# Softmax sums inverted once per unit and applied to the attention output, in a cross-attention block on one core

## The chip, the cores and the metric

The kernel runs on one core of one Trainium2 chip. The metric is the device time of one launch in microseconds (us). Inputs and outputs lie in HBM in float32.

## The reference, cut to what matters

Two batches of 512 rows with 160 features, a context of 154 rows with 256 features. First a layer of cross attention with 20 heads of 8 features (called L0 here, with an extra branch over the last 4 context rows), then a block with self attention, cross attention and a gated feed-forward layer, each behind a layer norm. The change is in L0's last step and in the self attention:

```python
# L0, end: text_out and ip_out are (B, S, 160)
out = text_out + ip_out
out = out @ W_out + b_out + residual
# self attention: 20 heads of 64, N = 512 rows per batch
n = layer_norm(x)
q, k, v = heads(n @ wq), heads(n @ wk), heads(n @ wv)
sim = einsum('bhid,bhjd->bhij', q, k) * 64 ** -0.5
attn = softmax(sim, axis=-1)
out = einsum('bhij,bhjd->bhid', attn, v)
x = x + merge(out) @ wo + bo
```

## The kernel before

The program writes one instruction list for each engine; semaphores order them. TensorE (PE) does matmuls and transposes, VectorE (DVE) and ScalarE (ACT) read its banks, GpSimd (POOL) works on SBUF alone, SyncE (SP) issues all transfers.

**L0** is 40 steps k (`for k in range(STEPS0)`), 20 for each batch. PE makes scores, transposes the exponentials (`turn0`, `turn_tail0`) and mixes them with the values (`mix0`). Side work ("turns", named in `AT_L0`) goes through bank 5: `put(name)` on PE, `after_turn(name)` on ACT and DVE. After step 19 batch 0 has a tail: `tail_sums`, `tail_text`, `tail_norms`, `tail_scale`, `tail_fused`, `tail_max`, `tail_shift`, `tail_exp`, `tail_masks`, `tail_masked` on DVE, POOL and ACT, the turns T_m_0 and T_t_0 (transposes of the 128 and the 32 last columns of the text part TX, line 1486), F_0 (transposes of the 80 columns of the other branch, line 1491), and x_0_0, x_0_1 (the product with W_out, three matmuls for each 128 rows, lines 1499 to 1501). Then come the first layer norm (`norm_stats`, `norm_var`, `norm_refine`, `norm_apply` at line 1019 on DVE, `norm_root` and `norm_tails` on ACT) and the turns n1_m_0, n1_t_0, k_0, q_0. Batch 1 has the same tail inside the self attention (`AT_SELF`). ACT takes `norm_tails(1, 0)` in its step 34, ahead of the copy PT0t that PE needs next.

**Self attention** is 80 steps z. A unit u is a batch and a pair of heads, four steps j = 0 to 3 of 128 query rows each; z = 4u + j. In step z the engines do, in this order:

- PE: `turn1(z-5)`: 8 transposes of exponentials into banks 3 and 4 (line 1605); `scores1(z)`: 6 matmuls (line 1592) into two of three banks, slot s = 2z + h in bank s % 3; `mix1(z-6)`: line 1620, both heads into bank 5, over four steps; then the turns of the step's end through banks 6 and 7: k and q of the next unit (j = 0, 1), in even units v (j = 2, 3), and the output projection o of unit u - 2 (j = 2, 3, line 1437).
- DVE: `inverse1(z-1)`: the reciprocal of the two sums (line 1128), and one head's 128x512 exponentials scaled by it (line 1131); `evac1(z-5)`: copy of bank 4 (line 1137); `max1(z)`: two reductions over a score bank (line 1144); the turns of the end: kL (line 1071) or qL (line 1081), for which DVE waits for ACT's copy kH or qH, and X additions (line 1025).
- ACT: `evac1(z-5)`: copy of bank 3; `exp1(z)`: two exponentials with their sums (line 773); `out1`, in steps 4u + 9: copy of bank 5 to oT; the turns of the end: kH, qH, vS.
- POOL: `normalise1(z)`: the other head's exponentials scaled (line 507), then in some steps splits of weights (lines 454 to 460), parts of batch 1's tail (`tail_text` is line 527) and bias additions.
- SP: weights for two units at a time (`load_raw`, `load_out`), each behind semaphores of POOL or PE.

PE takes the first transposes of a unit only when all 8 scalings are done (lines 1599, 1600). `mix1` of a new unit waits until oT has been copied (line 1615). Behind step 82 come the cross attention (lines 794, 1144 ff. as max2, 1634, 1659) and the feed-forward layer, which the change does not touch.

Of the kernel before, what the change touches and what calls it, by code (L numbers as in the profile page):

```python
# [27 lines left out]
RHT = TXTAIL + D0 + NIP  # L28
ST = 2 + D0 + NIP + NIP
# [23 lines left out]
AT_SELF = {8: ("T_m_1",), 9: ("T_t_1",), 16: ("F_1",), 17: ("x_1_0",), 20: ("x_1_1",), 28: ("n1_m_1",),  # L53
           29: ("n1_t_1",), 56: ("n2_m_0",), 57: ("n2_t_0",), 76: ("K_0",), 77: ("Q_0",), 78: ("V_0",)}
# [50 lines left out]
def cross_attention_block_kernel(nc, A, out):  # L105
# [6 lines left out]
    with ExitStack() as stack:  # L112
# [28 lines left out]
        wo0, wo0t = sb("wo0", [P, C]), sb("wo0t", [CT, C])  # L141
        VW0 = sb("VW0", [4 * HEADS, B, C])
# [31 lines left out]
        VB0 = sb0("VB0", [4 * HEADS, B, C])  # L174
        VT0, VT0t = sb0("VT0", [P, B, 4 * HEADS]), sb0("VT0t", [CT, B, 4 * HEADS])
# [11 lines left out]
        sb("pad_a", [P, 1900])  # L187
# [98 lines left out]
        den_ready, norm_ready, scaled_ready = sem("den_ready"), sem("norm_ready"), sem("scaled_ready")  # L286
# [6 lines left out]
        ff_out, x_final, stored = sem("ff_out"), sem("x_final"), sem("stored")  # L293

# [17 lines left out]
        def _(sp):  # L312
# [14 lines left out]
            sp.dma_start(wo0t[:, :], A["L0_xattn_W_out"][P:C, :]).then_inc(loaded_w0, 16)  # L327
            for k in range(3):
# [33 lines left out]
            for m in range(DUOS):  # L362
                sp.wait_ge(w_split, 12 * m) if m else None
                load_raw(("q", "k", "v"), "a1", m, raw_in)
                if m >= 1:
                    if m >= 3:
                        ready(sp, f"o_{2 * m - 5}_1")
                    load_out("a1", m - 1)
            load_kv2(0)
            load_kv2(1)  # L370
            sp.wait_ge(w_split, 12 * DUOS)
            load_raw(("q",), "a2", 0, rawx_in)
            sp.wait_ge(wx_split, 4)
            load_raw(("q",), "a2", 1, rawx_in)
            ready(sp, f"o_{UNITS - 5}_1")
            load_out("a1", DUOS - 1)
# [24 lines left out]
        def _(pool):  # L401
# [122 lines left out]
            def tail_text(b):  # L524

                pool.wait_ge(tail_ready, 4 * b + 1)
                pool.tensor_tensor(TX[:, :, :, :], sta[:, b * QT:(b + 1) * QT, :, 2:2 + D0], wide(h2, D0), ALU.mult)\
                    .then_inc(tx_ready, 1)
# [13 lines left out]
            def tail_masked(b):  # L542
                pool.wait_ge(tail_ready, 4 * b + 4)
                pool.tensor_tensor(f1[:, :, :, :], f2[:, :, :, :], wide(h3, NIP), ALU.mult).then_inc(fn_ready, 1)
# [3 lines left out]
            for k in range(STEPS0):  # L548
# [13 lines left out]
                if k == 20:  # L562
                    tail_text(0)
                if k == 24:
                    tail_fused(0)
                if k == 26:
                    tail_shift(0)
                if k == 28:
# [3 lines left out]
            for z in range(STEPS1):  # L572
                normalise1(z)
# [37 lines left out]
        def _(act):  # L611
# [80 lines left out]
            def after_turn(name):  # L692
# [18 lines left out]
                elif kind == "0VW":  # L711
                    copy(VW0[:, :, :], ready(act, name)[0:4 * HEADS, 0:2 * C].rearrange("p (b c) -> p b c", b=B))\
                        .then_inc(freed_act, 1)
                elif kind == "T" and at[0] == "m":
                    if at[1] == "1":
                        act.wait_ge(nl_ready, 2)
                    copy(nTm[:, :], ready(act, name)).then_inc(freed_act, 1)
                elif kind == "T":
                    copy(nTt[0:CT, :], ready(act, name)[0:CT, :]).then_inc(freed_act, 1)
                elif kind == "F":  # L720
                    copy(FT[:, :], ready(act, name)[0:4 * HEADS, :]).then_inc(freed_act, 1)
# [26 lines left out]
            for k in range(STEPS0):  # L748
# [4 lines left out]
                if k == 21:  # L753
                    tail_root(0)
                if k == 27:
                    tail_exp(0)
                if k == 33:
# [8 lines left out]
            def exp1(z):  # L766
                u, j = divmod(z, 4)
                if j == 0 and u >= 2:
                    act.wait_ge(t1_made, 8 * u - 8)
                for h in range(2):  # L770
                    s = 2 * z + h
                    act.wait_ge(max_made, s + 1)
                    act.activation(pr[:, u % 2, h, j, :], bank[s % 3], ACT.Exp, bias=nmax[:, u % 2, h, j:j + 1],  # L773
# [41 lines left out]
            for z in range(CROSS_AT + LAST2):  # L815
# [14 lines left out]
                if z >= 9 and z % 4 == 1 and z < STEPS1 + 9:  # L830
                    out1((z - 9) // 4)
# [39 lines left out]
        def _(dve):  # L871
# [226 lines left out]
            for k in range(STEPS0):  # L1098
# [5 lines left out]
                if k == 20:  # L1104
                    tail_sums(0)
                if k == 22:
                    tail_norms(0)
                if k == 23:
                    tail_scale(0)
                if k == 25:  # L1110
# [649 lines left out]
```

## Time and profile before

| what | us |
|---|---|
| median of 3 runs (735.78 to 740.23) | 735.99 |
| the profiled execution's own time | 738.25 |
| its span, first to last instruction | 736.5 |

One execution is profiled. The span is cut into stretches in us from its start. Busy time of PE includes the ends of pipelined matmuls; "PEld" is its weight load. A wait is given with the instruction that ended it.

### The profile page before, as it was taken

How to read it: one execution, taken by the hardware profiler on the slowest of the kernel's cores; microseconds unless marked ns; L12 is line 12 of the kernel's file. 1: busy time of each engine (PE TensorE's matmuls, PEld its weight loads, DVE VectorE, ACT ScalarE, POOL GpSimd, SP SyncE). 2: the span in 40 equal slices, each digit the busy share in tenths (PEclk: the TensorE clock that was granted, in tenths of full speed). 3: DMA queues.
4: the chain of work that ended last, by engine and by line, in shares of the span. 5: the costliest groups of instructions: out<-in, count | busy, mean ns of one | idle time of the engine just before them, and what ended most of it. 6: DMA issues, size and time to landing. Idle time of an engine off the chain costs nothing.

```text
span 736.5 us, 13831 instructions
## 1 busy us (share of the span) xinstructions
PE 687.0 (93%) x4596; PEld 500.5 (68%) x4596; DVE 512.7 (70%) x1447; ACT 426.4 (58%) x1388; POOL 338.0 (46%) x416
## 2 busy tenths in 40 slices
PE   6899999777899998999999899999999999999997
PEld 4698998754555655656565555565787788777785
DVE  4786797857877687677787867675576656766552
ACT  5687896645555555556566555564555555555541
POOL 2110052326757474656657475552444545555300
PEclk9999999999999999899999999999999999999999
DMA  3100011010101010101010120000511111110001
GB/s 100 20 1 2 12 29 49 1 48 1 39 0 49 0 48 1 47 0 48 10 38 10 39 67 14 21 1 10 135 53 51 51 51 53 51 51 10 1 1 36
DMA packets 31540, 22.99 MB, mean 31 GB/s; under 512 B 7186, under 2 KB 31246, under 8 KB 31470
## 3 DMA queue, kind: packets, MB, share of 16 engines
q1 hardware_dynamic: 31470, 22.10, 11.1%
q8 instruction: 38, 0.62, 0.4%
q14 instruction: 32, 0.26, 0.1%
HBM read 21.43 MB, written 0.66 MB: 30 GB/s over the span
## 4 chain that ended last, share of the span: by engine, by line
PE 53%; DVE 21%; ACT 17%; issue 6%; POOL 3%; SPq 0%; DMA 0%; DVEq 0%; ACTq 0%; POOLq 0%
ACT pr L773 10%; PE bank L1418 6%; DVE nmax L1144 5%; DVE pT L1137 4%; PE bank L1437 4%; PE bank L1634 4%; PE bank L1592 3%; PE bank L1665 3%; PE bank L1605 3%; PE bank L1659 3%; PE bank L1620 2%; PE bank L1395 2%; PE bank L1549 2%; ACT P L794 2%; PE bank L1422 2%
## 5 line engine op out<-in xcount | busy, mean ns | idle before, releaser
L507 POOL TENSOR_SCALAR pr<-pr,rden 128x512 f32<-128x512 f32 x80 | 147.1, 1839 | 144.3 <-DVE rden L1128 144.1
L773 ACT ACTIVATE pr<-bank,nmax 128x512 f32<-128x512 f32 x160 | 108.6, 684 | 145.3 <-DVE nmax L1144 145.3
L1144 DVE TENSOR_REDUCE nmax<-bank 128x1 f32<-128x512 f32 x160 | 102.4, 682 | 2.0 <-PE bank L1592 1.3
L794 ACT ACTIVATE P<-bank,nmax 128x154 f32<-128x154 f32 x160 | 60.2, 389 | 70.3 <-DVE nmax L1161 70.3
L1605 PE MATMUL bank<-ident,pr 128*128 128x128 f32 x640 | 85.4, 275 | 8.3 <-DVE pT L1137 4.1
L512 POOL TENSOR_TENSOR P<-P,rden 128x616 f32<-128x616 f32 x40 | 48.7, 1216 | 96.6 <-DVE rden L1149 96.6
L1620 PE MATMUL bank<-pT,vS 128*64 128x512 f32 x320 | 87.2, 623 | 1.6 <-ACT oT L613 1.4
L1605 PEld LDWEIGHTS bank<-ident,pr 128*128 128x128 f32 x640 | 74.4, 142 | 18.8 <-POOL pr L507 7.7
L1418 PE MATMUL bank<-GV,PT 128*128 128x162 f32 x320 | 61.6, 315 | 0.3 <-DVE sta L959 0.3
L658 ACT ACTIVATE P<-bank,nmax 128x150 f32<-128x150 f32 x160 | 59.8, 400 | 2.7 <-DVE sta L945 2.6
L1081 DVE SCALAR_TENSOR_TENSOR qL<-bank,qH 128x512 fp32r<-128x512 f32 x40 | 27.7, 692 | 47.9 <-ACT qH L613 47.9
L1025 DVE TENSOR_TENSOR X<-X,bank 128x320 f32<-128x320 f32 x84 | 40.5, 482 | 28.5 <-PE bank L1437 23.3
L442 POOL COPY P0t<-P 128x128 f32<-128x128 f32 x40 | 11.8, 294 | 104.8 <-ACT P L658 104.7
L1437 PE MATMUL bank<-w_o,oT 128*128 128x160 f32 x320 | 59.4, 308 | 0.1
L1437 PEld LDWEIGHTS bank<-w_o,oT 128*128 128x128 f32 x320 | 46.6, 192 | 17.6 <-issue 10.7
L1137 DVE COPY pT<-bank 128x512 f32<-128x512 f32 x80 | 54.7, 684 | 4.3 <-PE bank L1605 4.2
L1592 PE MATMUL bank<-kH,qH 64*128 64x512 f32 x160 | 40.2, 499 | 15.9 <-ACT pr L773 14.6
L613 ACT ACTIVATE pT<-bank 128x512 f32<-128x512 f32 x80 | 48.1, 601 | 10.2 <-PE bank L1605 10.2
L954 DVE CUSTOM_DVE_ANT_0 P<-bank,P 128x150 f32<-128x150 f32 x160 | 43.5, 309 | 14.5 <-PE bank L1422 11.8
L1418 PEld LDWEIGHTS bank<-GV,PT 128*128 128x128 f32 x320 | 48.1, 194 | 4.2 <-issue 1.8
L1131 DVE TENSOR_SCALAR pr<-pr,rden 128x512 f32<-128x512 f32 x80 | 43.5, 544 | 2.8
L1161 DVE TENSOR_REDUCE nmax<-bank 128x2 f32<-128x308 f32 x80 | 34.4, 472 | 3.3 <-PE bank L1634 2.6
(268 smaller groups left out, 1640.8 us busy)
## 6 DMA issues: line engine op xcount, KB each, us to landing
w_o<-in_L_xattn_a_wo SPq DMA_DIRECT2D x20, 160.0 KB, 2.3
raw_q<-in_L_xattn_a_wq SPq DMA_DIRECT2D x20, 128.0 KB, 2.0
wkx<-in_L_xattn_a_wk SPq DMA_DIRECT2D x10, 256.0 KB, 2.8
wvx<-in_L_xattn_a_wv SPq DMA_DIRECT2D x10, 256.0 KB, 3.2
rawt_q<-in_L_xattn_a_wq SPq DMA_DIRECT2D x60, 32.0 KB, 1.9
raw_k<-in_L_xattn_a_wk SPq DMA_DIRECT2D x10, 128.0 KB, 2.1
raw_v<-in_L_xattn_a_wv SPq DMA_DIRECT2D x10, 128.0 KB, 2.1
rawt_k<-in_L_xattn_a_wk SPq DMA_DIRECT2D x30, 32.0 KB, 1.8
```

The source lines that it names most:

```text
L507: pool.tensor_scalar(p, p, rden[:, u % 2, 0, j:j + 1], None, ALU.mult).then_inc(norm_ready, 1)
L512: pool.tensor_tensor(p, p, rden2[:, w % 3, :].rearrange("p (i o) -> p i o", o=1).broadcast_to([P, 4, T]), ALU.mult).then_inc(norm2_ready, 1)
L658: ins = act.activation(P0[:, k % 5, j, 0:TT], (bank01, bank23)[k % 2][:, j // 2, j % 2 * T:j % 2 * T + TT], ACT.Exp, bias=nmax0[:, k % 5, ...
L773: act.activation(pr[:, u % 2, h, j, :], bank[s % 3], ACT.Exp, bias=nmax[:, u % 2, h, j:j + 1], accum_out=den[:, u % 2, h, j:j + 1]).then_i ...
L794: ins = act.activation(P2[:, w % 3, i, 0:T], bank[s % 3][:, j * T:(j + 1) * T], ACT.Exp, bias=nmax2[:, w % 3, i:i + 1], accum_out=den2[:, ...
L1137: dve.tensor_copy(pT[:, y % 2, 1, :], bank[4]).then_inc(pt1_dve, 1)
L1144: dve.tensor_reduce(nmax[:, u % 2, h, j:j + 1], bank[s % 3], AX.X, ALU.max, negate=True)\
L1418: pe.matmul(bank67[:, k, j * RHS:(j + 1) * RHS], PT0[:, n % 2, 2 * k + j, :], GV[:, b, 4 * g + 2 * k + j, :], start=(j == 0), stop=False, ...
L1437: ins = pe.matmul(ps[:, j * C:(j + 1) * C], oT[:, unit[0] % 2, t], wo[:, unit[0] // 2 % 2, unit[0] % 2, :], start=True, stop=True)
L1592: ins = pe.matmul(bank[(2 * z + h) % 3], q[p][r, cols], k[p][r, :], start=(n == 0), stop=(n == 2))
L1605: ins = pe.transpose(bank[3 + h][:, t * P:(t + 1) * P], pr[:, u % 2, h, t, k * P:(k + 1) * P], ident[:, :])
L1620: ins = pe.matmul(bank[5][64 * h:64 * h + 64, :], vS[:, m % 2, k, lo:lo + 64], pT[:, y % 2, h, :], start=(k == 0), stop=(k == 3), skip_gro ...
```

## The change

1. Self attention's exponentials are no longer scaled. DVE takes the reciprocal of all 8 sums of a unit once, in step 4u + 4; SP writes them to HBM (128 x 2 x 4 values) and reads them back, each row of 512 broadcast to 64 partitions, into R (two transfers); DVE's new `out1`, in step 4u + 10, multiplies bank 5 by R into oT. ACT's `out1` and POOL's `normalise1` go. PE's `turn1` waits for the exponentials alone. SP's order of weight loads is written anew around `spread(u)`.
2. DVE's turns of the end of a step stand at the beginning of its next step.
3. The first three self steps use six score banks, bank s for slot s < 6.
4. L0's text columns 128 to 160 and the 80 of the other branch are put into one tile TXF of 112 columns, WV0 holds the matching rows of W_out and VW: one set of transposes and one matmul less for each 128 rows. Batch 0's tail and the first norm start one step earlier, `norm_apply` of both halves stands in step 33.

```diff
+HM = P // D0
+KF = 4 * HEADS + CT
...
-         14: ("0Vt_1",), 15: ("0Q_1_1",), 16: ("0Q_1_2",), 17: ("0Q_1_3",), 18: ("0Q_1_4",), 22: ("T_m_0",),
-         23: ("T_t_0",), 29: ("F_0",), 30: ("x_0_0",), 31: ("x_0_1",), 35: ("n1_m_0",), 36: ("n1_t_0",),
-         37: ("k_0",), 38: ("q_0",)}
-AT_SELF = {8: ("T_m_1",), 9: ("T_t_1",), 16: ("F_1",), 17: ("x_1_0",), 20: ("x_1_1",), 28: ("n1_m_1",),
+         14: ("0Vt_1",), 15: ("0Q_1_1",), 16: ("0Q_1_2",), 17: ("0Q_1_3",), 18: ("0Q_1_4",), 21: ("T_0",), 28: ("F_0",),
+         29: ("x_0_0",), 30: ("x_0_1",), 35: ("n1_m_0",), 36: ("n1_t_0",), 37: ("k_0",), 38: ("q_0",)}
+AT_SELF = {8: ("T_1",), 16: ("F_1",), 17: ("x_1_0",), 20: ("x_1_1",), 28: ("n1_m_1",), 29: ("n1_t_1",),
...
+        recips = nc.dram_tensor("recips", (2, 2, QT, P), F32).ap()
+        R = sb("R", [P, 2, S])
...
+        def score_bank(slot):
+
+            return bank[slot if slot < 6 else slot % 3]
...
+            for b in range(B):
+                sp.dma_start(WV0[4 * HEADS:KF, b, :], A["L0_xattn_W_out"][P:C, :]).then_inc(loaded_w0, 16)
...
+            def spread(u):
+
+                p = u % 2
+                sp.wait_ge(den_ready, u + 1)
+                sp.dma_start(recips[p].rearrange("h t p -> p h t"), rden[:, p, :, :], allow_slow_non_contiguous=True)\
+                    .then_inc(recips_out[p], 16)
+                sp.wait_ge(recips_out[p], 16 * (u // 2 + 1))
+                for h in range(2):
+                    sp.dma_start(R[64 * h:64 * h + 64, p, :], recips[p, h].rearrange("(a t) p -> a (t p)", a=1)
+                                 .broadcast_to([64, S])).then_inc(R_in[p], 16)
...
+            for u in range(UNITS):
+                spread(u)
+                if u % 2 and 3 <= (u + 5) // 2 < DUOS:
+                    m = (u + 5) // 2
+                    sp.wait_ge(w_split, 12 * m)
+                    load_raw(("q", "k", "v"), "a1", m, raw_in)
+                if u % 2 and 3 <= (u + 3) // 2 <= DUOS:
+                    m = (u + 3) // 2
+                    ready(sp, f"o_{2 * m - 5}_1")
+                    load_out("a1", m - 1)
...
-            def normalise1(z):
-                u, j = divmod(z, 4)
-                pool.wait_ge(den_ready, z + 1)
-                p = pr[:, u % 2, 0, j, :]
-                pool.tensor_scalar(p, p, rden[:, u % 2, 0, j:j + 1], None, ALU.mult).then_inc(norm_ready, 1)
...
-                if k == 20:
+                if k == 19:
                     tail_text(0)
...
                 if j == 0 and u >= 2:
                     act.wait_ge(t1_made, 8 * u - 8)
+                    act.wait_ge(den_ready, u - 1)
...
-            def out1(u):
-                act.wait_ge(pv1_made, 4 * u + 4)
-                copy(oT[:, u % 2, :], bank[5]).then_inc(o_ready, 1)
...
-                if k == 33:
+                if k == 32:
                     norm_root(1, 0)
...
+                if k == 32:
+                    norm_refine(1, 0)
                 if k == 33:
-                    norm_refine(1, 0)
                     norm_apply(0, 0)
-                if k == 34:
                     norm_apply(0, 1)
...
-            def inverse1(z):
-                u, j = divmod(z, 4)
-                dve.wait_ge(exp_made, 2 * z + 2)
-                dve.reciprocal(rden[:, u % 2, :, j], den[:, u % 2, :, j]).then_inc(den_ready, 1)
-                dve.wait_ge(den_ready, z + 1)
-                p = pr[:, u % 2, 1, j, :]
-                dve.tensor_scalar(p, p, rden[:, u % 2, 1, j:j + 1], None, ALU.mult).then_inc(scaled_ready, 1)
+            def inverse1(u):
+                dve.wait_ge(exp_made, 8 * u + 8)
+                dve.reciprocal(rden[:, u % 2, :, :], den[:, u % 2, :, :]).then_inc(den_ready, 1)
+
+            def out1(u):
+                dve.wait_ge(R_in[u % 2], 32 * (u // 2 + 1))
+                dve.wait_ge(pv1_made, 4 * u + 4)
+                dve.tensor_tensor(oT[:, u % 2, :], bank[5], R[:, u % 2, :], ALU.mult).then_inc(o_ready, 1)
...
-                if 1 <= z <= STEPS1:
-                    inverse1(z - 1)
+                if z >= 1:
+                    for name in turns1(z - 1)[2]:
+                        after_turn(name)
+                if z >= 10 and z % 4 == 2 and z < STEPS1 + 10:
+                    out1((z - 10) // 4)
+                if z % 4 == 0 and 4 <= z <= STEPS1:
+                    inverse1(z // 4 - 1)
...
-                for name in end:
-                    after_turn(name)
...
-            pe.wait_ge(loaded_w0, 16 * 4)
+            pe.wait_ge(loaded_w0, 16 * 6)
...
-                        pe.matmul(o, nTt[0:CT, t], wo0t[:, :], start=False, stop=False)
-                        ins = pe.matmul(o, FT[:, t], VW0[:, b, :], start=False, stop=True)
+                        ins = pe.matmul(o, FT[:, t], WV0[:, b, :], start=False, stop=True)
...
-                if z >= 1:
-                    pe.wait_ge(exp_made, 2 * z - 1)
+                if z >= 3:
+                    pe.wait_ge(exp_made, 2 * z - 1 if z > 3 else 2)
...
-                    pe.wait_ge(norm_ready, 4 * u + 4)
-                    pe.wait_ge(scaled_ready, 4 * u + 4)
+                    pe.wait_ge(exp_made, 8 * u + 8)
```

## Rows read from the trace of the kernel before

**Rows 1.** Busy time of each engine by stage: PE, PEld, DVE, ACT, POOL, then clock, DMA.
```profile
27.00:157.00 130.00, 122.52 (x874) 111.71 (x872) 98.41 (x521) 96.20 (x410) 32.23 (x69) 0.99 0.07 20
157.00:190.00 33.00, 24.27 (x139) 14.45 (x140) 23.20 (x44) 17.20 (x45) 19.75 (x18) 1.00 0.00 0
190.00:505.00 315.00, 297.69 (x1774) 183.28 (x1774) 235.86 (x488) 180.43 (x446) 189.59 (x175) 0.99 0.09 26
```

**Rows 2.** Exponentials on ACT, timeline, 160 in all: the first of steps 0, 8 and 79.
```profile
158.66 0.69 ACT L773 ACTIVATE pr<-bank,nmax 128x512 f32<-128x512 f32 x1 [4.19 <-DVE nmax L1144]
189.69 0.69 ACT L773 ACTIVATE pr<-bank,nmax 128x512 f32<-128x512 f32 x1 [2.87 <-DVE nmax L1144]
...
501.35 0.69 ACT L773 ACTIVATE pr<-bank,nmax 128x512 f32<-128x512 f32 x1 [1.46 <-DVE nmax L1144]
```

**Rows 3.** The chain that ended last, in order of time, once round in steps 64 and 65.
```profile
441.66 0.69 DVE kL L1071
...
442.86 0.68 DVE pT L1137
443.55 0.61 DVE nmax L1144
...
444.18 0.62 ACT pr L773
...
444.86 0.77 ACT pr L773 x2
445.63 0.49 ACT oT L613
446.11 0.50 ACT qH L613
...
446.63 0.69 DVE qL L1081
```

**Rows 4.** PE's timeline: starts of mixes, three stretches without a wait between them.
```profile
312.96 1.08 PE L1620 MATMUL bank<-pT,vS 128*64 128x512 f32 x4
...
317.44 1.08 PE L1620 MATMUL bank<-pT,vS 128*64 128x512 f32 x4
...
467.46 1.08 PE L1620 MATMUL bank<-pT,vS 128*64 128x512 f32 x4
...
470.98 1.08 PE L1620 MATMUL bank<-pT,vS 128*64 128x512 f32 x4
...
474.90 1.08 PE L1620 MATMUL bank<-pT,vS 128*64 128x512 f32 x4
```

**Rows 5.** DMA issues, KB each, median us to landing.
```profile
b1col<-in_L_xattn_ff_b SPq DMA_DIRECT2D x1, 5.0 KB, 5.0
brow<-in_L_xattn_a_bo SPq DMA_DIRECT2D x2, 80.0 KB, 3.5
```

**Rows 6.** PE's timeline in L0: a plain step, one with T_m_0, x_0_0, and n1_m_0 behind its wait.
```profile
94.68 0.53 PE L1387 MATMUL bank<-KB,QT 128*128 128x308 f32 x2
...
97.06 0.53 PE L1387 MATMUL bank<-KB,QT 128*128 128x308 f32 x2
...
99.91 0.53 PE L1387 MATMUL bank<-KB,QT 128*128 128x308 f32 x2
...
119.45 0.53 PE L1500 MATMUL bank<-wo0t,nTt 32*128 32x160 f32 x2
119.91 0.54 PE L1501 MATMUL bank<-VW,FT 80*128 80x160 f32 x2
...
138.87 0.91 PE L1507 MATMUL bank<-ident,XN 128*128 128x128 f32 x4 [2.76 <-ACT PT0t L613]
```

**Rows 7.** Busy time behind that wait (columns as in rows 1).
```profile
140.00:144.00 4.00, 4.00 (x25) 4.00 (x24) 2.49 (x12) 2.61 (x11) 1.65 (x3) 0.68 0.00 0
```

**Rows 8.** The chain that ended last, in step 7 (start, us, what).
```profile
186.82 1.28 POOL TX L527
```

**Rows 9.** PE's timeline at the end of the self attention.
```profile
505.01 1.09 PE L1605 MATMUL bank<-ident,pr 128*128 128x128 f32 x8 [1.24 <-POOL pr L507]
```

More of the change, by code:

```diff
@@ L49 @@
          7: ("0Q_0_4",), 8: ("0VB",), 9: ("0qm",), 10: ("0VT",), 11: ("0Q_1_0",), 12: ("0VW",), 13: ("0V_1",),
[3 rows of a table removed]
[L53 to L54 removed]
[2 rows of a table added]
+AT_SELF = {8: ("T_1",), 16: ("F_1",), 17: ("x_1_0",), 20: ("x_1_1",), 28: ("n1_m_1",), 29: ("n1_t_1",),
+           56: ("n2_m_0",), 57: ("n2_t_0",), 76: ("K_0",), 77: ("Q_0",), 78: ("V_0",)}
 AT_CROSS = {10: ("n2_m_1",), 11: ("n2_t_1",), 30: ("n3_m_0",), 31: ("n3_t_0",)}
@@ L285, in cross_attention_block_kernel @@
         s_made, max_made, exp_made, hi_made = sem("s_made"), sem("max_made"), sem("exp_made"), sem("hi_made")
-        den_ready, norm_ready, scaled_ready = sem("den_ready"), sem("norm_ready"), sem("scaled_ready")
+        den_ready = sem("den_ready")
+        recips_out, R_in = [[sem(f"{n}_{p}") for p in range(2)] for n in ("recips_out", "R_in")]
         t1_made, pt1_act, pt1_dve, pv1_made = sem("t1_made"), sem("pt1_act"), sem("pt1_dve"), sem("pv1_made")
@@ L361, in _ @@
             freed(sp, "0Vt_1")
-            for m in range(DUOS):
+            def spread(u):
[7 more added lines that the diff above has]
+                                 .broadcast_to([64, S])).then_inc(R_in[p], 16)
+            for m in range(3):
                 sp.wait_ge(w_split, 12 * m) if m else None
@@ L365, in _ @@
                 if m >= 1:
-                    if m >= 3:
-                        ready(sp, f"o_{2 * m - 5}_1")
                     load_out("a1", m - 1)
[L369 to L376, printed above, removed]
+            for u in range(UNITS):
[8 more added lines that the diff above has]
+                    load_out("a1", m - 1)
+                if u == 15:
+                    load_kv2(0)
+                    load_kv2(1)
+                    sp.wait_ge(w_split, 12 * DUOS)
+                    load_raw(("q",), "a2", 0, rawx_in)
+                if u == 17:
+                    sp.wait_ge(wx_split, 4)
+                    load_raw(("q",), "a2", 1, rawx_in)
             ready(sp, f"o_{UNITS - 3}_1")
@@ L711, in after_turn @@
                 elif kind == "0VW":
-                    copy(VW0[:, :, :], ready(act, name)[0:4 * HEADS, 0:2 * C].rearrange("p (b c) -> p b c", b=B))\
+                    copy(WV0[0:4 * HEADS, :, :], ready(act, name)[0:4 * HEADS, 0:2 * C].rearrange("p (b c) -> p b c", b=B))\
                         .then_inc(freed_act, 1)
-                elif kind == "T" and at[0] == "m":
-                    if at[1] == "1":
+                elif kind == "T":
+                    if at[0] == "1":
                         act.wait_ge(nl_ready, 2)
                     copy(nTm[:, :], ready(act, name)).then_inc(freed_act, 1)
-                elif kind == "T":
-                    copy(nTt[0:CT, :], ready(act, name)[0:CT, :]).then_inc(freed_act, 1)
                 elif kind == "F":
-                    copy(FT[:, :], ready(act, name)[0:4 * HEADS, :]).then_inc(freed_act, 1)
+                    copy(FT[:, :], ready(act, name)[0:KF, :]).then_inc(freed_act, 1)
                 elif kind in ("n1", "n2", "n3"):
@@ L772, in exp1 @@
                     act.wait_ge(max_made, s + 1)
-                    act.activation(pr[:, u % 2, h, j, :], bank[s % 3], ACT.Exp, bias=nmax[:, u % 2, h, j:j + 1],
+                    act.activation(pr[:, u % 2, h, j, :], score_bank(s), ACT.Exp, bias=nmax[:, u % 2, h, j:j + 1],
                                    accum_out=den[:, u % 2, h, j:j + 1]).then_inc(exp_made, 1)
@@ L829, in _ @@
                     exp2(w)
-                if z >= 9 and z % 4 == 1 and z < STEPS1 + 9:
-                    out1((z - 9) // 4)
                 for name in middle:
@@ L1143, in max1 @@
                     dve.wait_ge(s_made, s + 1)
-                    dve.tensor_reduce(nmax[:, u % 2, h, j:j + 1], bank[s % 3], AX.X, ALU.max, negate=True)\
+                    dve.tensor_reduce(nmax[:, u % 2, h, j:j + 1], score_bank(s), AX.X, ALU.max, negate=True)\
                         .then_inc(max_made, 1)
@@ L1482, in put @@
                 elif kind == "T":
-                    b, cols = int(at[1]), slice(0, P) if at[0] == "m" else slice(P, C)
-                    pe.wait_ge(tx_ready, b + 1)
+                    pe.wait_ge(tx_ready, int(at[0]) + 1)
                     for t in range(QT):
-                        ins = pe.transpose(ps[0:cols.stop - cols.start, t * P:(t + 1) * P],
-                                           TX[:, t, :, :].rearrange("p h d -> p (h d)")[:, cols], ident[:, :])
+                        ins = pe.transpose(ps[:, t * P:(t + 1) * P], TX[:, t, :, :].rearrange("p h d -> p (h d)"),
+                                           ident[:, :])
                 elif kind == "F":
@@ L1591, in scores1 @@
                         r = slice(64 * h, 64 * h + 64)
-                        ins = pe.matmul(bank[(2 * z + h) % 3], q[p][r, cols], k[p][r, :], start=(n == 0), stop=(n == 2))
+                        ins = pe.matmul(score_bank(2 * z + h), q[p][r, cols], k[p][r, :], start=(n == 0), stop=(n == 2))
                         if n == 2:
```

47 lines of the change are left out of this document (24 added, 23 removed).

## The prediction

> **What bounds the kernel now.** I read the busy times by stage first. PE is the fullest engine in all three stretches [rows 1]: 122.5 of 130 us in L0, 24.3 of 33 at the start of the self attention, 297.7 of 315 in its body. But busy PE counts the ends of pipelined matmuls, so I measured steps by the starts of ACT's exponentials instead: step 0 at 158.66, step 8 at 189.69, step 79 at 501.35 [rows 2]. The 71 steps from 8 to 79 take 311.7 us, 4.39 each. The chain of waits shows why this is more than PE needs. In a step with a k or q turn it does not run over PE at all: from the end of kL (442.35) DVE takes 0.51 us for the reciprocal and the start of the scaling, copies pT (0.68), reduces (0.61), ACT takes 0.62 and 0.77 for its two exponentials, copies oT (0.49) and qH (0.50), and DVE is at qL, 4.97 us after it began kL [rows 3]. PE's own need is read where it did not wait, from mix to mix: 3.92 us for a step with k or q (470.98 to 474.90), 3.52 with o alone (467.46 to 470.98), 4.48 with v and o (312.96 to 317.44) [rows 4]. So k and q steps are bound by the round DVE, ACT, DVE, the v steps by PE, and the stage alternates between them.
>
> **The change part by part.**
>
> *Scaling goes.* DVE loses 80 reciprocals and scalings, POOL all of its scalings. On DVE's round that is the 0.51 us between kL and pT in every step, and DVE no longer waits for ACT's exponentials of the step before. In step 4u + 1 ACT's copy of oT (0.49) leaves the round too. What is left for kL to qL is 0.69 + 0.68 + 0.61 + 0.62 + 0.77 + 0.50 + about 0.1 of gaps = 3.98 us [rows 3], against PE's 3.92 [rows 4]: the two nearly meet, and PE becomes the bound, since the round starts every unit with slack from the o steps.
>
> *Added.* One reciprocal of 8 values in a unit (taken as a 0.16 us row would be, hidden). `out1` on DVE is one 128x512 operation with one side in a bank: nearest are kL and qL, 0.69 us [rows 3]. It stands ahead of pT in step 4u + 10, right behind qL, and PE's first mix of the next unit waits for it. Counting from PE's end of q: ACT's qH, qL and `out1` take 0.1 + 0.5 + 0.69 + 0.69 plus gaps, about 2.2 us; PE meanwhile has transposes and scores, the part of its 3.92 us that is neither mix (1.01) nor q (about 1.0), 1.9 us [rows 4]. So PE waits 0.3 us in each unit; bounds 0 (DVE ahead) and 0.7 (all of `out1`). Behind `out1` pT, the reductions and the exponentials are 0.7 late, but the o step has that slack.
>
> *PE's packed time.* A pair of units is 4 steps of 3.92, 2 of 4.48, 2 of 3.52 = 31.7 us, 3.96 a step. For steps 8 to 79 that is 281.6 us. Side turns in this stretch: F_1 and the transposes of two norms and x_1, 0.44 to 1.5 us each, 6.1 together. `out1` waits 18 x 0.3 = 5.4. In the four steps where a norm's halves nTm and nTl (about 1.5 us) join the round, it is 5.5 us against PE's 4.4: 4.5. DVE's part of batch 1's tail: 2, taken between 0 and 5. Sum 299.6 against 311.7: **12.1 us gained**. Ends: all packed, 287.7, gain 24; if every round keeps its place, gain 2.
>
> *Start of the self attention.* Here PE has no transposes, and the round alone counts (step times from the timeline whose ends are [rows 2]). Steps 0 and 1 take 3.89 and lose 0.5 each; steps 2 and 3 (2.80) lose reciprocal and scaling and fall to ACT's two exponentials and a copy, 2.0; steps 4 and 5 fall from 4.49 to 4.0; 6 and 7, in which POOL's scalings and splits held tail_text back so that it stood on the chain [rows 8], from 8.66 to 7.1. Together 31.0 to 25.9: **5.1 gained**, between 3 and 7. The six banks let PE put out scores of steps 1 and 2 early; this hides the 1.0 us from an exponential to the next scores, which is inside the sums above. They add nothing after step 2.
>
> *Transfers.* `spread` writes 1024 single floats and reads two broadcasts. Nearest: b1col, 1280 single floats, landed in 5.0 us; brow, a broadcast, in 3.5 [rows 5]. With issues about 10 us behind the reciprocal. The reciprocal stands in step 4u + 4, `out1` in step 4u + 10, six steps or 23.8 us later. SP may be in a `load_raw` (about 7 us of issuing) when an even unit comes: 2 to 3 us late. Price 0; cover left 11 us. The bounds are 0 and, if a round trip took all of 24 us, the first 0.1 of a stall.
> The Trainium skill speaks against this (DMA: Bandwidth & Descriptors, section "Rules for kernel authors"): a strided last dimension lowers to one descriptor for each element, and the same page puts most of a transfer's fixed cost on the receipt of the write, longest for HBM. The b1col row agrees that such a transfer is slower than one with long rows; it would not change the sum by what the cover leaves.
>
> *Side banks first.* The turns of step z stood last in DVE's step z and now stand first in step z + 1, with nothing between. Once `inverse1` is gone the order of DVE's instructions is the same. Price exactly 0.
>
> *L0's end.* One of two T turns goes: a plain step takes 2.38 us from scores to scores (94.68 to 97.06), one with such a turn 2.85 (to 99.91): 0.5 gained. The 32-row matmul takes 0.46 us for each 128 rows (119.45 to 119.91), four times: 1.8 [rows 6]. `norm_apply` ends one DVE step earlier; ACT's `norm_tails`, ahead of the PT0t copy, made PE wait 2.76 us [rows 6]. DVE's reduction and the four products of a step, about 2.3 us, leave that wait: 2.2 gained. Behind it the granted clock was 0.68 on average over 4 us, part of the time at the lower level, 1.2 GHz, after PE had idled [rows 7]; 4 x (1 - 0.68) = 1.3 gained. Sum **5.8**, between 2.5 (the wait only moves to nh or F_0) and 6.5. The two more loads ahead of V_0 cost SP about a us of issuing; bounds 0 and 1, and 0 is taken, as PE has the transposes of X and the first projections before it.
>
> *End of the self attention.* PE waited 1.24 us for POOL's last scaling [rows 9]: **1.2 gained**. POOL's free time and ACT's 12 us of oT copies are off the path otherwise: 0.
>
> **Sum.** 12.1 + 5.1 + 5.8 + 1.2 = 24.2. The profiled execution took 738.25 (span 736.5); less 24.2 is 714.0. It lies 2.26 above the median of the runs, so 735.99 becomes 711.8; I say **712 us**.
>
> **The rivals.**
> (a) *PE packed throughout.* For it: rounds of 3.98 and 3.92 nearly meet, and DVE falls from 236 busy us [rows 1] to some 200 of 300 (72 scalings and reciprocals of 0.65 less, 18 `out1` of 0.7 more). Against: `out1` right behind qL. Gain 24 + 7 + 6.5 + 1.2 = 38.7, so 697.
> (b) *The round keeps the pace.* `out1` and qL delay pT and the reductions in the same step, and the k and q steps stay at 4 us or above, with no slack coming from the o steps; the body gains about 3, the start 3, L0 4, the end 1: 11, so 725. For it: v steps are at PE's bound already and gain nothing.
> (c) *The transfers land after `out1`*, the rival on the slower side. DVE then stands at `out1` with pT, the reductions and the X additions behind it, PE at the mix, ACT at the next exponentials, and PE's idle time brings the lower clock of [rows 7]. It decides from 24 us between reciprocal and landing. To lose 1% (7.4 us) on top of the 24 gained it takes 1.6 us of stall in each of 20 units, a trip of 25 us and more, 2.5 times my estimate; at 26 us: 752 less its hidden share, about 745. The rows speak against it; only the number of floats written one by one to HBM speaks for it, as no row shows such a write.
> (d) *The parts do nothing that they say.* True of the side banks; if it were true of the six banks and the L0 tail too, 718, inside the range.
>
> **How the numbers follow.** My case 0.60, its own range 705 to 720; (a) 0.20; (b) 0.13; (c) 0.04; the rest, 0.03, a gain under 7 us for a mix of small reasons. A change of about 1% (7.4 us) is what a measurement tells from none. Slower by more than 1%: (c), 0.04. Within 1%: the rest and the worst of (b), 0.07. Faster: 0.89. The range takes (b) to 725 and (a) down to 700, its lower end left out in part.
>
> **What would show it right or wrong.** In the profile after: from step 8 to step 79 some 300 us (above 308: the round kept the pace; below 292: packed); step 0 to 8 some 26; k and q steps of 3.9 to 4.0 from exponential to exponential; PE's wait at L1620's place for DVE's oT at 0.3 us each; no wait of DVE for R; the 2.76 us wait at n1_m_0 below 1. I am wrong if DVE waits for a transfer, if PE's wait for oT is above 0.7, or if the gain lies in a stage not named here.

## The result, and the profile after

The changed kernel takes 716.01 us, the median of 4 runs (715.24 to 717.42). The kernel before took 738.11 on the same chip, the median of 4 runs (735.78 to 740.47). The ratio is 0.9703, with a 95% interval of 0.967 to 0.9736: 22 us gained. The forecast was 712.0, its range 700 to 725. Of the 4 us between 712 and 716, 2.1 come from the kernel before, whose median was 735.99 when the forecast was made, and 2.1 from the gain (24.2 forecast). The profiled execution took 715.24, its span is 713.2.

The page of the kernel after, busy time by engine and the first line of the chain that ended last:

```profile
PE 677.7 (95%) x4572; PEld 497.5 (70%) x4572; DVE 480.5 (67%) x1327; ACT 419.8 (59%) x1366; POOL 191.9 (27%) x338
...
PE 75%; ACT 10%; DVE 9%; issue 5%; POOL 0%; SPq 0%; DMA 0%; DVEq 0%; ACTq 0%
```

PE now holds three quarters of the chain, against 53% before. Busy time by stage, against [rows 1], and four short stretches in which the granted clock fell (PEclk, the number right behind POOL's):

```profile
27.00:157.00 130.00, 123.45 (x885) 111.24 (x883) 100.52 (x526) 97.73 (x414) 32.45 (x70) 1.00 0.08 20
157.00:190.00 33.00, 29.41 (x162) 18.69 (x163) 22.49 (x42) 21.47 (x55) 9.36 (x16) 0.90 0.07 10
190.00:505.00 315.00, 305.44 (x1887) 192.60 (x1886) 214.12 (x393) 179.12 (x453) 58.16 (x103) 0.99 0.22 49
160.00:165.00 5.00, 2.88 (x15) 1.99 (x15) 2.56 (x6) 3.76 (x10) 3.54 (x8) 0.77 0.03 0
165.00:170.00 5.00, 5.00 (x19) 3.58 (x19) 2.50 (x5) 2.53 (x6) 0.00 (x0) 0.55 0.08 4
...
274.00:278.00 4.00, 2.66 (x7) 1.08 (x8) 3.00 (x5) 1.45 (x4) 0.00 (x0) 0.67 0.18 66
278.00:282.00 4.00, 4.00 (x24) 2.56 (x24) 2.47 (x4) 1.27 (x3) 0.00 (x0) 0.90 0.00 0
```

The time by stage is read from ACT's exponentials, as in [rows 2]; here the first of steps 0, 8 and 79 in the timeline after:

```profile
153.72 0.69 ACT L798 ACTIVATE pr<-bank,nmax 128x512 f32<-128x512 f32 x1 [4.19 <-DVE nmax L1164]
...
180.07 0.69 ACT L798 ACTIVATE pr<-bank,nmax 128x512 f32<-128x512 f32 x1 [0.62 <-DVE nmax L1164]
...
478.81 0.69 ACT L798 ACTIVATE pr<-bank,nmax 128x512 f32<-128x512 f32 x1 [1.45 <-DVE nmax L1164]
```

| stage | before | after | gained | forecast |
|---|---|---|---|---|
| to step 0 (L0) | 158.66 | 153.72 | 4.9 | 5.8 |
| steps 0 to 8 | 31.03 | 26.35 | 4.7 | 5.1 |
| steps 8 to 79 | 311.66 | 298.74 | 12.9 | 12.1 |
| behind step 79, to the span's end | 235.15 | 234.39 | 0.8 | 1.2 |

Inside the body the steps of an odd unit are 3.89, 4.52, 3.21 and 3.60 us from exponential to exponential, those of an even one 3.90, 4.51, 4.12 and 4.55. The second of them is the q step, and the timeline of such a step shows what stands in it:

```profile
354.78 0.60 ACT L639 ACTIVATE qH<-bank 128x512 fp32r<-128x512 f32 x1
355.27 0.59 ACT L639 ACTIVATE pT<-bank 128x512 f32<-128x512 f32 x1
355.41 0.69 DVE L1100 SCALAR_TENSOR_TENSOR qL<-bank,qH 128x512 fp32r<-128x512 f32 x1 [0.94 <-ACT qH L639]
...
356.01 0.68 DVE L1151 TENSOR_TENSOR oT<-bank,R 128x512 f32<-128x512 f32 x1
...
356.61 0.68 DVE L1157 COPY pT<-bank 128x512 f32<-128x512 f32 x1
356.75 0.20 PEld L1639 LDWEIGHTS bank<-pT,vS 128*64 128x64 f32 x4 [0.68 <-DVE oT L1151]
356.75 1.08 PE L1639 MATMUL bank<-pT,vS 128*64 128x512 f32 x4 [0.25 <-DVE oT L1151]
357.21 1.28 DVE L1164 TENSOR_REDUCE nmax<-bank 128x1 f32<-128x512 f32 x2
```

DVE has been idle for 0.94 us when qH arrives, then takes qL, the new `out1`, pT and the reductions in one row, and PE's mix waits for oT. `out1` delays pT and all behind it by 0.60 us (356.01 to 356.61). PE's weight load waits 0.68 us for oT, its matmul 0.25.

### The profile page after: what moved, and what is told of

It is laid out like the page before. It is cut to its first block, busy times and chain, and to the rows that moved or that the text cites. A ratio compares the mean times of both kernels' runs of the same rounds, so it can differ in the third digit from the quotient of the medians.

```text
span 713.2 us, 13643 instructions
## 1 busy us (share of the span) xinstructions
PE 677.7 (95%) x4572; PEld 497.5 (70%) x4572; DVE 480.5 (67%) x1327; ACT 419.8 (59%) x1366; POOL 191.9 (27%) x338
## 4 chain that ended last, share of the span: by engine, by line
PE 75%; ACT 10%; DVE 9%; issue 5%; POOL 0%; SPq 0%; DMA 0%; DVEq 0%; ACTq 0%
PE bank L1639 9%; PE bank L1624 8%; PE bank L1612 8%; PE bank L1460 6%; PE bank L1441 6%; ACT pr L798 4%; PE bank L1653 4%; PE bank L1684 3%; PE bank L1451 3%; PE bank L1678 3%; PE bank L1569 2%; PE bank L1418 2%; PE bank L1454 2%; PE bank L1453 2%; PE bank L1452 2%
## 5 line engine op out<-in xcount | busy, mean ns | idle before, releaser
L1164 DVE TENSOR_REDUCE nmax<-bank 128x1 f32<-128x512 f32 x160 | 102.7, 684 | 10.2 <-PE bank L1612 10.1
L1157 DVE COPY pT<-bank 128x512 f32<-128x512 f32 x80 | 54.8, 685 | 12.9 <-PE bank L1624 12.9
L484 POOL CAST wh_q<-raw_q 128x256 fp32r<-128x256 f32 x10 | 4.0, 399 | 152.1 <-DMA rawt_v<-in_L_xattn_a_wv 111.2
L1639 PEld LDWEIGHTS bank<-pT,vS 128*64 128x64 f32 x320 | 16.2, 135 | 38.4 <-issue 29.0
```

The source lines that it names most:

```text
L1157: dve.tensor_copy(pT[:, y % 2, 1, :], bank[4]).then_inc(pt1_dve, 1)
L1164: dve.tensor_reduce(nmax[:, u % 2, h, j:j + 1], score_bank(s), AX.X, ALU.max, negate=True)\
L1639: ins = pe.matmul(bank[5][64 * h:64 * h + 64, :], vS[:, m % 2, k, lo:lo + 64], pT[:, y % 2, h, :], start=(k == 0), stop=(k == 3), skip_gro ...
```

## Experiments

Ten kernels were run. Each ratio is taken against the kernel before on the same chip: 736.28 us for experiments 1 to 4, 737.02 for 5, 6, 8 and 10, 737.22 for 7 and 9. "The changed kernel" or 716.0 is the kernel of the section above, measured beside a kernel before of 738.11, so differences of a us or two from it say little.

### 1. `out1` ahead of the turns of the step before

My theory was that what is left between the kernel and a packed PE is the place of `out1`: it stands behind qL, which waits for ACT, though its own inputs are there long before.

```diff
             for z in range(CROSS_AT + LAST2):
+                if z >= 10 and z % 4 == 2 and z < STEPS1 + 10:
+                    out1((z - 10) // 4)
                 if z >= 1:
                     for name in turns1(z - 1)[2]:
                         after_turn(name)
-                if z >= 10 and z % 4 == 2 and z < STEPS1 + 10:
-                    out1((z - 10) // 4)
```

> The changed kernel with DVE's out1 put ahead of the turns of the step before (ahead of qL) instead of behind them. In the changed kernel the step from 4u + 1 to 4u + 2 takes 4.51 us where its neighbour takes 3.89, and I put the 0.6 down to out1 (0.68 us) standing between qL and pT. Theory: ahead of qL it falls into the 0.9 us in which DVE waits for ACT's qH anyway; the step falls to 3.9 to 4.0, some 0.5 us in each of 18 units and 2 more in each of the two units with a norm in them, so 11 to 14 us less: 702 to 705 us. Rival: the round of DVE and ACT keeps the pace whatever stands in that gap, or out1 now waits for PE's mix; then 712 to 716.

Measured: 703.93 us (701.88 to 704.41), ratio 0.9558, interval 0.9542 to 0.9574. It beats both kernels, by 12 us the changed one. Its timeline in a q step, with PE's next mix:

```profile
346.04 0.69 DVE L1151 TENSOR_TENSOR oT<-bank,R 128x512 f32<-128x512 f32 x1
...
347.06 0.69 DVE L1100 SCALAR_TENSOR_TENSOR qL<-bank,qH 128x512 fp32r<-128x512 f32 x1 [0.33 <-ACT qH L639]
...
347.67 0.68 DVE L1157 COPY pT<-bank 128x512 f32<-128x512 f32 x1
...
348.10 1.08 PE L1639 MATMUL bank<-pT,vS 128*64 128x512 f32 x4
348.27 1.28 DVE L1164 TENSOR_REDUCE nmax<-bank 128x1 f32<-128x512 f32 x2
```

`out1` now fills time in which DVE waited for qH. PE's mix shows no wait, the q step is 3.91 us, and a pair of units 16.78 + 14.87 = 31.65, as long as the packed pair of my prediction (31.7). Steps 8 to 79 take 288.66 against 287.7 for "all packed". The slow stretches of the changed kernel are gone too:

```profile
157.00:190.00 33.00, 28.98 (x178) 17.81 (x176) 23.49 (x45) 22.03 (x57) 9.35 (x16) 1.00 0.10 22
190.00:505.00 315.00, 312.65 (x1966) 199.75 (x1965) 220.82 (x419) 185.37 (x482) 64.63 (x113) 1.00 0.22 51
```

Not all of that is the edit's doing. The first `out1` stands in step 10, and yet steps 0 to 8 take 24.38 us here against 26.35: that is the clock, which experiment 2 takes up. The body alone, steps 8 to 79, gives 10.1 us.

### 2. Three score banks from the first step

```diff
         def score_bank(slot):
-            return bank[slot if slot < 6 else slot % 3]
+            return bank[slot % 3]
...
-                if z >= 3:
-                    pe.wait_ge(exp_made, 2 * z - 1 if z > 3 else 2)
+                if z >= 1:
+                    pe.wait_ge(exp_made, 2 * z - 1)
```

> The changed kernel with score bank slot % 3 from the first step on, as before the change. The prediction gave the six banks almost nothing beyond hiding 1.0 us between an exponential and the next scores in steps 1 to 3. Theory: 1 to 3 us slower than the changed kernel, 717 to 719. Rival: with six banks PE runs ahead, then stands still for 2.1 us before step 4 and the granted clock falls to 0.55 for some 5 us behind it; with three banks it idles in smaller pieces and keeps its clock, and the time is the same or 1 to 2 us less, 714 to 716.

Measured: 715.9 us (715.53 to 716.24), ratio 0.9727 (0.9711 to 0.9743), against 716.0. The theory falls and the rival holds: the six banks are worth nothing in time. In the changed kernel step 2 is short (1.81 us, 2.56 with three banks), but the early scores also let PE run ahead and then wait 2.12 us at 163.06 for ACT. The clock falls to 0.77 and 0.55 in the two stretches there (160 to 165 and 165 to 170, above). Step 3 takes 3.32 us and step 4 5.17, against 2.62 and 3.89 with three banks, and steps 0 to 8 take 26.35 against 25.10. The profile with three banks gives that back in the body, in unit 14 (23.23 us against 20.27), where its clock is 0.50 from 390 to 394 behind a wait of 2.56 us that the changed kernel has too, without the fall. The kernel of experiment 1 has the same six banks and the same wait, but keeps its clock; there step 3 takes 2.63 us, step 4 3.89. First PE's row in the changed kernel and in that of experiment 1, then the two stretches of the kernel with three banks:

```profile
163.06 0.80 PE L1612 MATMUL bank<-kH,qH 64*128 64x512 f32 x2 [2.12 <-ACT pr L798]
...
162.26 0.50 PE L1612 MATMUL bank<-kH,qH 64*128 64x512 f32 x2 [2.10 <-ACT pr L798]
```

```profile
160.00:165.00 5.00, 3.31 (x24) 2.32 (x23) 2.81 (x6) 3.55 (x10) 1.07 (x4) 1.00 0.00 0
165.00:170.00 5.00, 5.00 (x34) 3.71 (x30) 3.39 (x7) 2.84 (x8) 2.45 (x6) 1.00 0.09 1
```

### 3. The L0 part alone

The kernel before with item 4 of the change and nothing else: joined product, tail and first norm one step earlier. (The same pad as in the changed kernel.)

> The kernel before with the L0 part of the change alone: joined product, tail and first norm one step earlier, both loads of W_out's last rows. Self attention as before. Theory: step 0 of the self attention starts 5 us earlier (the changed kernel: 153.7 against 158.7) and batch 1's tail, with fewer matmuls, saves another 1 to 2: 730 to 732 us. Rival: what L0 gains is given back at the start of the self attention, 735 to 738.

Measured: 729.92 us (729.75 to 732.08), ratio 0.9923 (0.9908 to 0.9939): 6.4 us gained. Not all of it lies in L0. Step 0 comes at 153.87 us (158.66 before); steps 0 to 8 take 31.88 us against 31.03, with a clock of 0.50 from 160 to 165; and steps 8 to 79 take 307.36 against 311.66, of which 2.6 lie in units 4 and 5, where batch 1's joined product stands.

### 4. No transfers

This kernel sets R to one once. It leaves out the normalisation of the self attention's output.

```diff
             def spread(u):
                 p = u % 2
                 sp.wait_ge(den_ready, u + 1)
-                sp.dma_start(recips[p]...)
-                sp.wait_ge(recips_out[p], 16 * (u // 2 + 1))
-                for h in range(2):
-                    sp.dma_start(R[64 * h:64 * h + 64, p, :], ...)
...
+            link(dve.memset(R[:, :, :], 1.0))
...
             def out1(u):
-                dve.wait_ge(R_in[u % 2], 32 * (u // 2 + 1))
```

> The changed kernel without the transfers of the reciprocals: R is set to 1 once at the start and DVE does not wait for it, so the attention output is left without its normalisation. Theory: the trip of about 15 us is wholly covered by six steps, so the time is that of the changed kernel, 715 to 717. Rival: the 20 480 single floats and SP's time cost something through the weight loads, for which GpSimd waits 111 us in total; then 3 us or more less, below 713.

Measured: 715.72 us (713.99 to 719.36), ratio 0.973 (0.97 to 0.976), against 716.0. The transfers cost nothing that these runs can tell.

### 5. `out1` first and three banks

The edits of 1 and 2 together.

> The kernel with out1 first (703.9 us) and the score banks as before, three in turn from the first step on; PE waits again for the first exponential of each step in steps 1 to 3. With out1 behind the k or q turn the six banks were worth nothing, though the start of the self attention was 0.7 us shorter without them. Theory (the early scores save nothing, since the exponentials set the start): 703 to 704.5. Rival (the banks save something that the dips of the clock in the body had hidden): 705 to 706.

Measured: 703.2 us (703.18 to 704.02), ratio 0.9546 (0.9531 to 0.9562). The interval overlaps that of experiment 1, so the banks show no worth in the time here either. In the profiles steps 0 to 8 take 25.11 us here and 24.38 in experiment 1, both at full clock, so that the early scores save 0.7 us where the clock holds; the runs are too coarse for it. This is the lowest median of all; who wants the simpler of two equal kernels takes this one.

### 6. The reciprocals written twice

```diff
                 sp.dma_start(recips[p]..., rden[:, p, :, :], ...).then_inc(recips_out[p], 16)
+                sp.wait_ge(recips_out[p], 16 * (2 * (u // 2) + 1))
+                sp.dma_start(recips[p]..., rden[:, p, :, :], ...).then_inc(recips_out[p], 16)
-                sp.wait_ge(recips_out[p], 16 * (u // 2 + 1))
+                sp.wait_ge(recips_out[p], 16 * (2 * (u // 2) + 2))
```

> The changed kernel, in which each unit's reciprocals are written to HBM twice, the second write waiting for the first, before R is read. This puts some 9.5 us on the trip from the reciprocal to R, 14.5 us, and takes it to the 24 us that my prediction named as the cover. Theory A (the cover is the distance from the reciprocal to out1, six steps): a stall of 0 to 1 us in each of 20 units, 716 to 736. Theory B (SP takes the transfers of one unit after another and stands in each wait, so that its own time for a unit, two landings of 9 us and a load of weights of 7 us in every second unit, exceeds the 16 us that a unit lasts): the delays add up, a unit takes 22 to 24 us, 830 to 880.

Measured: 881.86 us (880.84 to 882.87), ratio 1.1968 (1.1938 to 1.1999). Theory B, 2 us beyond its range. DVE now waits for R in 17 of 20 units, in us in total, times and longest:

```profile
DVE oT L1154 <- DMA R<-recips: 130.2, 17, 17.9
```

### 7. R read twice

This lengthens the trip by less than the cover that the distance leaves, so that distance and SP's own time part.

```diff
+                for i in range(2):
                     for h in range(2):
                         sp.dma_start(R[64 * h:64 * h + 64, p, :], ...).then_inc(R_in[p], 16)
+                    sp.wait_ge(R_in[p], 64 * (u // 2) + 32 * i + 32)
...
-                dve.wait_ge(R_in[u % 2], 32 * (u // 2 + 1))
+                dve.wait_ge(R_in[u % 2], 64 * (u // 2 + 1))
```

> The changed kernel, in which SP reads R twice in each unit and waits for each reading to land; DVE's out1 waits for the second. The trip from reciprocal to R grows by some 4 to 6 us, from 14.5 to about 20, less than the 24 between the reciprocal and out1, and SP's own time for a unit by some 7. Theory A (only the trip against the distance counts): no change, 714 to 718. Theory B (SP must also fit: for two units it needs 2 x 9.7 + 7 = 26.5 us of the 32.3 now, and 40 then): some 8 us are lost in each of the 7 pairs of units that have a load of weights, less the 5 us of cover, and about 1 us in the others: 755 to 780.

Measured: 802.84 us (800.35 to 806.95), ratio 1.0898 (1.0859 to 1.0937). Theory B again, and more than it priced. Two timelines explain it. First SP in the changed kernel, over two units (a row is the issuing, the time up to the next row is waiting):

```profile
347.64 0.37 SPq L377 DMA_DIRECT2D recips<-rden  x1
356.19 1.08 SPq L381 DMA_DIRECT2D R<-recips  x2
357.32 0.58 SPq L357 DMA_DIRECT2D raw_q<-in_L_xattn_a_wq  x1
...
363.92 0.42 SPq L362 DMA_DIRECT2D w_o<-in_L_xattn_a_wo  x1
364.72 0.39 SPq L377 DMA_DIRECT2D recips<-rden  x1
373.43 2.89 SPq L381 DMA_DIRECT2D R<-recips  x2
379.94 0.37 SPq L377 DMA_DIRECT2D recips<-rden  x1
```

From 347.64 to 379.94 is one pair of units, 32.3 us. SP is taken for 9.6 by the first unit's transfers, 7.0 by the load of weights and 11.6 by the second unit's, 28.3 in all. Only some 4 us are free. Then SP with R read twice:

```profile
359.23 4.84 SPq L382 DMA_DIRECT2D R<-recips  x4
366.62 0.36 SPq L357 DMA_DIRECT2D raw_q<-in_L_xattn_a_wq  x1
...
372.86 0.47 SPq L377 DMA_DIRECT2D recips<-rden  x1
383.00 4.55 SPq L382 DMA_DIRECT2D R<-recips  x4
389.89 0.37 SPq L377 DMA_DIRECT2D recips<-rden  x1
401.34 4.75 SPq L382 DMA_DIRECT2D R<-recips  x4
408.31 0.36 SPq L357 DMA_DIRECT2D raw_q<-in_L_xattn_a_wq  x1
```

SP is never free. From one load of weights to the next, 366.62 to 408.31, it spends 6.2 + 10.1 + 6.9 + 11.5 + 7.0 = 41.7 us on a pair (the first row above belongs to the unit before). I had reckoned 40, so the occupancy was nearly right; that is 9.4 us over the 32.3 of the changed kernel, and 66 for the seven pairs with a load. Steps 8 to 79 take 367.15 us against 298.74, which is 68 of the 87 us lost. What the theory had too low is what it took off for the cover, and the end: behind step 79 it takes 253.26 us against 234.39, because the last units' `out1` still stand there. DVE waits 10.78 us for R in one of them, and PE with it:

```profile
562.49 1.98 PE L1641 MATMUL bank<-pT,vS 128*64 128x512 f32 x4 [10.22 <-DVE oT L1153]
```

### 8. The second norm_apply of L0 a step later

Made from the kernel of experiment 1: `norm_apply(0, 1)` back from step 33 to step 34.

> The kernel with out1 first (703.9 us) and the second half of batch 0's first norm_apply back in L0's step 34, everything else of L0 as changed. My prediction gave the wait at n1_m_0 2.2 us and the clock behind it 1.3. Theory: 2 to 3.5 us of it come back, 706 to 707.5, with a wait of PE of over 2 us at n1_m_0. Rival (the wait went with the tail's earlier steps, or it only moves to another place): 703.5 to 705.

Measured: 704.72 us (704.33 to 709.4), ratio 0.9575 (0.955 to 0.9601). By the time it is the rival's case, 0.8 us more than experiment 1 with intervals that overlap. But the profile shows a part of the theory, a wait that the kernel of experiment 1 does not have:

```profile
135.05 0.66 PE L1528 MATMUL bank<-ident,XN 128*128 128x128 f32 x4 [1.56 <-ACT PT0t L639]
```

So one late `norm_apply` brings back 1.56 of the 2.76 us, and no slow clock behind it (1.00 from 136 to 144). What of it reaches the time is too small for these runs; the part on L0 below reads it from the profiles.

### 9. The whole tail of L0 a step later

Also from the kernel of experiment 1. All steps of batch 0's tail and first norm are those of before, the joined product stays (T_0, F_0, x_0_0 and x_0_1 behind steps 22, 29, 30 and 31, and so on).

> The kernel with out1 first (703.9 us), with the whole tail of batch 0 and the first norm of L0 back at the steps of before (all one step later, the second norm_apply in step 34), while the joined product stays. Theory by the last run (norm_apply alone was worth 0.8 us, so the moved steps are worth little and the matmuls saved are most of L0's gain): 704 to 706. Rival (my prediction: the wait of 2.76 us at n1_m_0 and the slow clock behind it went with the earlier steps): 2.2 + 1.3 us come back, 706.5 to 708, with PE's wait at n1_m_0 above 2 us.

Measured: 706.74 us (705.66 to 709.14), ratio 0.9585 (0.9561 to 0.9608). Against experiment 1 that is 2.8 us by the medians and 2.0 by the ratios (0.0027 of 737), whose intervals still overlap; the time is the rival's case (706.5 to 708). What the profile shows is clearer. PE's row at n1_m_0, and the clock of that stretch and the next:

```profile
138.99 0.66 PE L1528 MATMUL bank<-ident,XN 128*128 128x128 f32 x4 [2.76 <-ACT PT0t L639]
```

```profile
140.00:144.00 4.00, 3.83 (x21) 3.66 (x21) 2.37 (x10) 2.57 (x11) 1.65 (x3) 0.61 0.00 0
144.00:150.00 6.00, 4.93 (x36) 4.43 (x34) 3.81 (x18) 4.60 (x18) 2.68 (x5) 1.00 0.19 50
```

The wait is back to the hundredth (2.76, as in [rows 6]) and the slow stretch with it (0.68 in [rows 7]). In the kernel of experiment 1 the clock from 140 to 144 is 1.00, and the longest wait of PE there is 1.3.

The profiled execution is the slowest of this kernel's five (709.14), and it lost 3 us before anything that was changed: the scores from which on all these kernels run alike for 60 us start at 31.45 here, at 28.71 in the kernel before and at 27.77 in experiment 1. These scores and the first exponential of step 0, in the kernel before, in experiment 1 and here:

```profile
28.71 0.53 PE L1387 MATMUL bank<-KB,QT 128*128 128x308 f32 x2
...
27.77 0.53 PE L1410 MATMUL bank<-KB,QT 128*128 128x308 f32 x2
152.93 0.69 ACT L798 ACTIVATE pr<-bank,nmax 128x512 f32<-128x512 f32 x1 [4.19 <-DVE nmax L1164]
...
31.45 0.53 PE L1411 MATMUL bank<-KB,QT 128*128 128x308 f32 x2
158.84 0.69 ACT L798 ACTIVATE pr<-bank,nmax 128x512 f32<-128x512 f32 x1 [4.19 <-DVE nmax L1165]
```

### 10. The side banks read at the end of the step

The changed kernel with the turns of DVE back at the end of the loop's body.

> The changed kernel (716.0 us) with DVE's side banks read again at the end of its step instead of first in the next. In both the instructions of DVE stand in the same order, as out1 and the reciprocal stand behind the side banks here too. Theory: the same time, 714.5 to 717.5. Rival (the place matters): a difference of over 2 us.

Measured: 715.98 us (714.58 to 718.51), ratio 0.9721 (0.9698 to 0.9743), against 716.0. No difference, as it must be: the instructions of DVE are the same in the same order.

## Why the prediction came out right, and where it did not

**The body, 12.1 forecast, 12.9 measured.** The k and q rounds fell as said: k steps are 3.9 us, and PE is the bound wherever `out1` doesn't stand. The price of `out1` was right too: a clean pair of units is 17.08 + 15.22 = 32.30 us against 31.65 with `out1` first, 0.32 a unit where I had 0.3. PE's wait at the mix, 0.25 in the row above, was to be 0.3. What the forecast left out is that the delay also goes round by pT and the reductions: the q step becomes 4.51 us, and the step behind it (3.21, not 3.46) gives part of it back. The four norm steps were put at 5.5 us each, 4.5 in all; they take 5.43, 6.17, 5.41 and 6.17, the 0.6 of `out1` on top of the second of each pair. Units 7 and 14 are 20.06 and 20.27 us, 4.8 more together than with `out1` first (17.49 and 18.09). That is more than I said of them. Part of unit 7's time is the clock of 0.67 from 274 to 278, behind a wait of 2.62 us that experiment 1 does not have. In experiment 2 nearly the same wait (2.59) has no slow clock behind it, and unit 7 takes 18.39.

```profile
275.34 1.98 PE L1639 MATMUL bank<-pT,vS 128*64 128x512 f32 x4 [2.62 <-issue]
```

**Rival (a), packed throughout.** It was right about what is possible and wrong about this kernel. Its objection, "`out1` right behind qL", was the whole distance: experiment 1 removes that alone, and its steps 8 to 79 come within 1 us of the packed ones (288.66 against 287.7). Its time, 703.9, stays 7 us above the rival's 697.

**The start, 5.1 forecast, 4.7 measured.** The sum came out near by luck; its terms did not. Steps 2 and 3 were to take 2.0 us each, by the six banks: they take 1.81 and 3.32, and 1.81 and 2.63 where the clock holds (experiment 1), so the banks save 0.7 and not what the term had. The slow clock at 160 to 170 costs step 3 0.7 us and step 4 1.28; I had not foreseen it. Against that, steps 6 and 7 were to take 7.1 us and take 5.57, and steps 0 and 1 3.3 each instead of 3.39.

**L0, 5.8 forecast, 4.9 in the profile, 6.4 in the run of the part alone.** The wait at n1_m_0 and the slow clock behind it were named and sized right: 2.76 us and 0.61 to 0.68, gone after. What took them away was named in part. I gave it to the end of `norm_apply` alone; in experiment 8 this brings back 1.56 us of the wait, and the whole wait and the slow clock come back only in experiment 9, where all of the tail is a step later. Single executions start up to 3.7 us apart, so I measure from the scores named in experiment 9 to the first exponential of step 0:

| kernel | us |
|---|---|
| before | 129.95 |
| experiment 9: joined product, tail late | 127.39 |
| experiment 8: joined product, one `norm_apply` late | 126.83 |
| the changed kernel | 125.26 |
| experiment 1 | 125.16 |

The earlier tail is worth 2.2 us against 3.5 forecast, 1.7 of them by `norm_apply`. It removes 2.8 us at the wait, but the turns that it moves make the steps before that 0.7 longer. The joined product is worth 2.6 against 2.3: the two steps with x_0_0 and x_0_1 fall from 4.75 us to 3.4, which is all of it; the dropped T turn shortens its own step by 0.7, and two of the next steps are longer by as much. What the 5.8 left out is batch 1: its joined product is in the body, and with it the part's run comes to 6.4. These are single executions, one for each kernel.

**The end, 1.2 forecast, 0.8 measured**, which is within what one execution can tell.

**Transfers, side banks.** Both cost 0, by experiments 4 and 10. But my account of the transfers' safety was wrong in two numbers and in its rule. The write of 1024 single floats lands in 9.2 us and not in the 5.0 of b1col [rows 5], by the profile's table of DMA issues (median from issue to landing):

```profile
R<-recips SPq DMA_DIRECT2D x40, 128.0 KB, 3.5
...
recips<-rden SPq DMA_DIRECT2D x20, 4.0 KB, 9.2
```

The Trainium skill's warning about one descriptor for each element (DMA: Bandwidth & Descriptors, "Rules for kernel authors") agrees: packets under 512 bytes rose from 7186 to 28658. Experiment 4 shows that this costs nothing as long as it is covered. The distance in the program was even longer than I took: 25.7 us from a reciprocal at 347.41 to its `out1` at 373.09, with R issued 8.8 us and landed some 12.3 us after the reciprocal. So by distance 13 us were free. Yet experiment 7, which by itself adds only 5 to 6 us to the trip (10.1 + 6.9 and 11.5 + 7.0 against 12.3), loses 87 us. What has to fit is SP's own time: 28.3 of 32.3 us for each pair of units. Rival (c) asked for the right event, with the wrong point from which it decides. Not a trip of 25 us decides, but, by this reckoning, some 2 us more of SP's time in each unit; no run tried an amount that small.

**Parts of the gain.** L0 6.4, banks 0, side banks 0, transfers 0. From 736.3 less 6.4 to 716.0 that leaves 14 us for the scaling with its new `out1`, by difference and not by a run of its own, and 12 more that it would have brought in another place.

## What to carry to other kernels

When an operation moves to another engine, place it by when its inputs are there and not by when its output is needed: behind an instruction that waits, it makes the wait longer for all that follows; ahead of it, it fills the wait. Here the same 0.68 us operation, 20 times, was worth 12 us by its place in one list. And a transfer behind which its queue waits must be reckoned twice: the trip against the distance to its reader, and the queue's whole occupancy, waits included, against the period of the loop; the second was the tighter one here (4 us of 32 against 13 of 26).

## What the runs showed of the hardware that I had not expected

- A 4 KB write of 1024 single floats from SBUF to HBM took 9.2 us to land (median of 20), 2.6 times as long as a broadcast reading of 128 KB (3.5). With a busier queue, in experiment 7, the median was 11.4, and two such writes held SP for 10.1 and 11.5 us.
- Short idle time of PE is followed by the lower clock in some executions and places only. In the changed kernel a wait of 2.12 us at 163.06 is followed by matmuls of 0.80 us (0.50 at the full clock) up to 169. The kernel of experiment 1 has nearly the same start and a clock of 1.00 there. All eight profiled kernels with six banks have this wait, 2.10 to 2.12 us, and seven of them a lower clock behind it. Shorter waits do not always spare it: with a wait of 1.78 and one of 1.12 us, experiment 3 has a clock of 0.50 from 160 to 165, while the kernel before, with 1.81 and 1.77, has 1.00. With PE kept fed in the body, 312.65 busy us of 315, no stretch of it has a lower clock. The small differences between single executions of these kernels, 1 to 3 us, come from this in part, and so no cause below that size is called settled here.
